# Three accumulators, deeper row buffers and split weight loads in the expert phase of a four-layer kernel

## What was changed

The number of sums becomes a constant, three: add n goes to sum n mod 3 and waits for add n-3. The third sum is zeroed in the earlier phase with the second, and the combine loads and adds three sums. The row buffers go from four to eight, with ScalarE's own stages three tiles further behind its loads. The weights of an expert come in two transfers: all 128 partitions without the last 256 columns, and 48 partitions of those last columns; the remaining 80 rows, which were zeros in DRAM, are zeroed once in SBUF by a memset, for which the first load waits. TensorE reads the slot numbers of both weight uses at the start of a step.

```diff
@@ -39,6 +39,7 @@
 WX = KD * 2 * FE + KF * D
 XT = 160
 NW = 8
+NS = 3
 ZW = 1076
 XW = D + 1 + 2 * TOPK
 FF = 1024
@@ -557,10 +558,11 @@
             for i in range(XT * XW // w):
                 sp.dma_start(slots[:, i * w:(i + 1) * w], zeros[:, :]).then_inc(zero_sem, 16)
 
-            flat_ = sum_dram[1].rearrange("(p r) d -> p (r d)", p=P)
-            for lo in range(0, flat_.shape[1], w):
-                hi = min(lo + w, flat_.shape[1])
-                sp.dma_start(flat_[:, lo:hi], zeros[:, 0:hi - lo]).then_inc(zero_sem, 16)
+            for more in sum_dram[1:]:
+                flat_ = more.rearrange("(p r) d -> p (r d)", p=P)
+                for lo in range(0, flat_.shape[1], w):
+                    hi = min(lo + w, flat_.shape[1])
+                    sp.dma_start(flat_[:, lo:hi], zeros[:, 0:hi - lo]).then_inc(zero_sem, 16)
             sp.dma_start(sum_dram[0][T:T + P, :], zeros[:, 0:D]).then_inc(zero_sem, 16)
 
         @block.tensor
@@ -1292,13 +1294,14 @@
 
 
 
-    NB = 4
+    NB = 8
     YB = 8
+    UP = YB * NS
     with ExitStack() as ctx:
         sb, ps, sem = opener(nc, ctx, "ex")
         ld_w = [sem(f"ld_w{i}") for i in range(NW)]
         ld_x = [sem(f"ld_x{i}") for i in range(NB)]
-        added = [sem(f"added{i}") for i in range(2)]
+        added = [sem(f"added{i}") for i in range(NS)]
         y_free, begun, mine_ok, part_ok, score_ok, none_ok, idx_ok = (
             sem(n) for n in ("y_free", "begun", "mine", "part", "score", "none", "idx"))
         xt_ps, xt_ok, gv_ps, sg_ok, h_ok, ht_ps, ht_ok, y_ps, y_ok, pad_ok = (
@@ -1325,20 +1328,28 @@
         def _(pool):
             pool.sem_inc(xt_ps, NB)
             pool.memset(h[:, :, FE:KF * P], 0.0).then_inc(pad_ok, 1)
-
-            def add(n, k):
-                if not (isinstance(n, int) and n < 2):
-                    pool.wait_ge(added[k % 2], 8 * (n - k % 2))
+            pool.memset(w_[:, :, WX - D:WX], 0.0).then_inc(pad_ok, 1)
+
+            def add(n, k, turns):
+
+                if not (isinstance(n, int) and n < NS):
+                    pool.wait_ge(added[k % NS], 16 * turns)
                     pool.sem_inc(y_free, 1)
                 pool.wait_ge(y_ok, n + 3)
                 pool.sem_inc(begun, 1)
-                pool.indirect_dma_start(sum_dram[k % 2], bass.IndirectOffsetOnAxis(idx[k][:, 0:1], 0), y[k][:, :], None,
-                                        compute_op=ALU.add).then_inc(added[k % 2], 16)
+                pool.indirect_dma_start(sum_dram[k % NS], bass.IndirectOffsetOnAxis(idx[k % YB][:, 0:1], 0),
+                                        y[k % YB][:, :], None, compute_op=ALU.add).then_inc(added[k % NS], 16)
 
             pool.wait_ge(zero_sem, 16 * n_zero)
-            pipeline(pool, XT, YB, (1, add))
-            for done in added:
-                pool.wait_ge(done, 8 * XT)
+            for n in range(UP):
+                add(n, n, n // NS)
+            with pool.Fori(1, XT // UP) as c:
+                for k in range(UP):
+                    add(UP * c + k, k, YB * c + k // NS)
+            for n in range(XT // UP * UP, XT):
+                add(n, n, n // NS)
+            for i, done in enumerate(added):
+                pool.wait_ge(done, 16 * len(range(i, XT, NS)))
 
         @block.sync
         def _(sp):
@@ -1350,9 +1361,11 @@
                 w = slot(sp, n)
 
                 sp.wait_ge(y_ps, n + 1)
-                sp.dma_start(w_[:, ds(w, 1), :].rearrange("p o f -> p (o f)"),
-                             w_in[ds(e, 1)].rearrange("o p f -> p (o f)"), cond=new).then_inc(ld_w[k], 16)
-
+                for part, cols in ((slice(0, P), slice(0, WX - D)), (slice(0, FE - P), slice(WX - D, WX))):
+                    sp.dma_start(w_[part, ds(w, 1), cols].rearrange("p o f -> p (o f)"),
+                                 w_in[ds(e, 1), part, cols].rearrange("o p f -> p (o f)"), cond=new).then_inc(ld_w[k], 16)
+
+            sp.wait_ge(pad_ok, 2)
             pipeline(sp, XT, NW, (0, load))
 
         @block.tensor
@@ -1366,15 +1379,23 @@
                 last.then_inc(ht_ps, 1)
 
             def x_part(n, k):
-                pe.wait_ge(ld_x[k % NB], 4 * (n - k % NB) + 16)
+                pe.wait_ge(ld_x[k % NB], 16 // NB * (n - k % NB) + 16)
                 for c in range(KD):
                     last = pe.transpose(p_x[k % 2][:, c * P:(c + 1) * P], xs[:, k % NB, c * P:(c + 1) * P],
                                         st.c("ident"))
                 last.then_inc(xt_ps, 1)
 
+            at = {}
+
+            def gv_slot(n, k):
+                at["gv"] = slot(pe, n)
+
+            def y_slot(n, k):
+                at["y"] = slot(pe, n)
+
             def gv_part(n, k):
-                w = slot(pe, n)
-                pe.wait_ge(ld_w[k], 2 * (n - k) + 16)
+                w = at["gv"]
+                pe.wait_ge(ld_w[k], 4 * (n - k) + 32)
                 pe.wait_ge(xt_ok, n + 1)
                 for c in range(KD):
                     last = pe.matmul(p_gv[k % 2][:, 0:2 * FE], xt[:, k % 2, c, :],
@@ -1383,7 +1404,7 @@
                 last.then_inc(gv_ps, 1)
 
             def y_part(n, k):
-                w = slot(pe, n)
+                w = at["y"]
                 pe.wait_ge(ht_ok, n + 1)
                 pe.wait_ge(y_ok, n + 1)
                 for c in range(KF):
@@ -1393,7 +1414,7 @@
                                      start=c == 0, stop=c == KF - 1)
                 last.then_inc(y_ps, 1)
 
-            pipeline(pe, XT, NW, (3, h_part), (0, x_part), (1, gv_part), (4, y_part))
+            pipeline(pe, XT, NW, (1, gv_slot), (4, y_slot), (3, h_part), (0, x_part), (1, gv_part), (4, y_part))
 
         @block.scalar
         def _(act):
@@ -1417,7 +1438,7 @@
                 act.activation(ht[:, k % 2], p_h[k % 2][:, 0:KF * P].rearrange("p (c t) -> p c t", c=KF),
                                ACT.Copy).then_inc(ht_ok, 1)
 
-            pipeline(act, XT, NB, (5, take_h), (2, take_x), (0, load), (3, gate))
+            pipeline(act, XT, NB, (8, take_h), (5, take_x), (0, load), (6, gate))
 
         @block.vector
         def _(dve):
@@ -1439,7 +1460,7 @@
 
 
             def match(n, k):
-                dve.wait_ge(ld_x[k % NB], 4 * (n - k % NB) + 16)
+                dve.wait_ge(ld_x[k % NB], 16 // NB * (n - k % NB) + 16)
                 dve.tensor_tensor(mine[:, k, :], xs[:, k % NB, D + 1:D + 1 + TOPK],
                                   st.c("slots")[:, ds(n, 1)].to_broadcast([P, TOPK]), ALU.is_equal).then_inc(mine_ok, 1)
 
@@ -1466,30 +1487,33 @@
     with ExitStack() as ctx:
         sb, ps, sem = opener(nc, ctx, "cb")
         y_ok, stat, agg = (sem(n) for n in ("y", "stat", "agg"))
-        ld = [[sem(f"ld{i}_{b}") for b in range(B)] for i in range(2)]
-        more = sb("more", [P, NT, D])
+        ld = [[sem(f"ld{i}_{b}") for b in range(B)] for i in range(NS)]
+        more = [sb(f"more{i}", [P, NT, D]) for i in range(1, NS)]
         stats = sb("stats", [P, NT, 6])
         block = ctx.enter_context(nc.Block())
 
         @block.sync
         def _(sp):
             for b in range(B):
-                for i, dst in enumerate((yout, more)):
+                for i, dst in enumerate((yout, *more)):
                     sp.dma_start(dst[:, b * TB:(b + 1) * TB, :],
                                  sum_dram[i][b * L:(b + 1) * L, :].rearrange("(t p) d -> p t d", p=P)
                                  ).then_inc(ld[i][b], 16)
-            for i in range(2):
+            for i in range(NS):
                 for b in range(B):
                     sp.wait_ge(ld[i][b], 16)
 
         @block.vector
         def _(dve):
             for b in range(B):
-                for i in range(2):
+                own = slice(b * TB, (b + 1) * TB)
+                dve.wait_ge(ld[0][b], 16)
+                for i in range(1, NS):
                     dve.wait_ge(ld[i][b], 16)
-                own = slice(b * TB, (b + 1) * TB)
-                dve.tensor_tensor(yout[:, own, :], yout[:, own, :], more[:, own, :], ALU.add).then_inc(y_ok, 1)
-                dve.wait_ge(y_ok, b + 1)
+                    if b + i > 1:
+                        dve.wait_ge(y_ok, (NS - 1) * b + i - 1)
+                    dve.tensor_tensor(yout[:, own, :], yout[:, own, :], more[i - 1][:, own, :], ALU.add).then_inc(y_ok, 1)
+                dve.wait_ge(y_ok, (NS - 1) * (b + 1))
                 for n in range(b * TB, (b + 1) * TB):
                     dve.bn_stats(stats[:, n, :], yout[:, n, :]).then_inc(stat, 1)
             dve.wait_ge(stat, NT)
@@ -2124,7 +2148,7 @@
 
     kvb_dram = nc.dram_tensor("kvb_dram", (T, H, KVW), F32, kind="Internal").ap()
     xs_dram = nc.dram_tensor("xs_dram", (XT * P, XW), F32, kind="Internal").ap()
-    sum_dram = [nc.dram_tensor(f"sum{i}_dram", (T + P, D), F32, kind="Internal").ap() for i in range(2)]
+    sum_dram = [nc.dram_tensor(f"sum{i}_dram", (T + P, D), F32, kind="Internal").ap() for i in range(NS)]
     with ExitStack() as ctx:
         def sb(c, name, shape, dt=F32):
```

(2 more changed lines are left out.)

## What the kernel has to compute

```python
E, K, H, F_EXP = 64, 6, 256, 176
def _swiglu(x, g, v, o):
    return jax.nn.silu(x @ g) * (x @ v) @ o
scores = softmax(x @ w_router.T)
topw, topi = top_k(scores, K)
combine = zeros((T, E)).at[arange(T)[:, None], topi].add(topw)
routed = sum over e of combine[:, e, None] * _swiglu(x, wg[e], wv[e], wo[e])
shared = _swiglu(x, swg, swv, swo)
return routed + shared
```

## Where the time went without the edit

| what | value |
|---|---|
| time, median of three runs | 1778.79 us |
| profiled execution, own time / span | 1782.81 us / 1781.1 us |
| TensorE / VectorE / ScalarE / GpSimd busy | 73% / 50% / 32% / 34% of the span |
| mean granted TensorE clock | 0.826 of full speed |
| first gate-and-value matmul / last output matmul of the expert loop starts | 665.1 us / 1110.6 us |
| indirect adds of the loop: count, mean, busy in all | 160, 1558 ns, 249.3 us |
| GpSimd idle before them, of it until an earlier add landed | 213.8 us, 145.9 us |
| TensorE idle before the row transposes until rows landed | 37.0 us |
| software DMA queue / SyncE queue / ScalarE queue, moved | 34.21 / 89.60 / 22.57 MB |

### Profiler output for the unedited kernel

How to read it: one execution, slowest core, us unless ns; L and a number is a source line. 1 busy time by engine, 2 the same in 40 slices (tenths; PEclk the granted TensorE clock), 3 DMA queues, 4 the chain that set the end, 5 groups by cost and what they waited for, 6 DMA issues and landing times. The chain is left out here.

```text
span 1781.1 us, 51701 instructions
## 1 busy us (share of the span) xinstructions
PE 1299.9 (73%) x17016; PEld 903.9 (51%) x17018; DVE 898.9 (50%) x3047; ACT 574.6 (32%) x1508; POOL 613.9 (34%) x684
## 2 busy tenths in 40 slices
PE   4764115786456629999999999077999999379994
PEld 2454115784332216666666677055666666346663
DVE  3463794657781204444444454353446456346664
ACT  3421002433421103333333333134234444423333
POOL 0010002471227744555555566244111111124443
PEclk9855556998557759999999999588589889689997
DMA  2089870000003327888888866400000000100001
GB/s 77 11 118 64 250 307 3 1 0 6 2 31 122 133 100 190 205 207 206 204 204 208 195 109 94 109 19 6 1 2 2 2 2 2 38 34 0 0 0 47
DMA packets 114512, 147.42 MB, mean 83 GB/s; under 512 B 43008, under 2 KB 94464, under 8 KB 114176
## 3 DMA queue, kind: packets, MB, share of 16 engines
q1 hardware_dynamic: 63600, 89.60, 20.2%
q0 software_dynamic: 27648, 34.21, 11.2%
q10 hardware_dynamic: 23184, 22.57, 4.6%
HBM read 138.87 MB, written 67.24 MB: 116 GB/s over the span
## 5 line engine op out<-in xcount | busy, mean ns | idle before, releaser
L1335 POOL DMA_INDIRECT sum_dram<-ex_y,ex_idx x160 | 249.3, 1558 | 213.8 <-DMA sum_dram<-ex_y,ex_idx 145.9
L1380 PE MATMUL ex_p_gv<-ex_w,ex_xt 128*128 x640 | 223.7, 472 | 22.6 <-ACT ex_xt L1407 11.4
L1391 PE MATMUL ex_p_y<-ex_w,ex_ht 128*128 x640 | 165.5, 381 | 0.1
L1380 PEld LDWEIGHTS ex_p_gv<-ex_w,ex_xt 128*128 128x128 f32 x640 | 109.9, 192 | 69.8 <-issue 35.6
L1763 ACT ACTIVATE at_pt<-at_p_r 128x256 f32<-128x256 f32 (+3 forms) x128 | 90.0, 704 | 162.6 <-PE at_p_r L1839 158.3
L1391 PEld LDWEIGHTS ex_p_y<-ex_w,ex_ht 128*128 128x128 f32 x640 | 119.2, 190 | 45.8 <-issue 12.8
L1716 POOL TENSOR_SCALAR_AFFINE_SELECT at_pt<-at_pt 128x512 f32<-128x512 f32 x64 | 40.8, 637 | 255.3 <-ACT at_pt L1763 255.3
L1839 PE MATMUL at_p_r<-at_q,ad_kt 32*128 32x128 f32 x1280 | 123.4, 327 | 0.6
L1281 POOL DMA_INDIRECT xs_dram<-dp_stg,dp_posu x96 | 93.1, 969 | 49.0 <-issue 25.0
L1839 PEld LDWEIGHTS at_p_r<-at_q,ad_kt 32*128 32x128 f32 x1280 | 96.3, 217 | 25.6 <-issue 17.5
L1412 ACT ACTIVATE ex_sg<-ex_p_gv 128x176 f32<-128x176 f32 x160 | 50.8, 318 | 158.3 <-PE ex_p_gv L1380 156.3
(11 more groups left out here) (262 smaller groups left out, 2698.5 us busy)
## 6 DMA issues: line engine op xcount, KB each, us to landing
ex_w<-in_w_x SPq DMA_DIRECT2D x160, 608.0 KB
xs_dram<-zeros SPq DMA_DIRECT2D x40, 538.0 KB, 7.6
ex_xs<-xs_dram ACTq DMA_DIRECT2D x160, 134.5 KB
kvb_dram<-kvb SPq DMA_DIRECT2D x4, 1088.0 KB
mkv<-kvb_dram SPq DMA_DIRECT2D x64, 68.0 KB
sum_dram<-ex_y,ex_idx POOLq DMA_INDIRECT x160
sum_dram<-zeros SPq DMA_DIRECT2D x4, 538.0 KB, 9.1
x_res<-in_x SPq DMA_DIRECT2D x4, 512.0 KB, 7.1
```

The lines of the kernel that those rows point to most:

```text
L1335: pool.indirect_dma_start(sum_dram[k % 2], bass.IndirectOffsetOnAxis(idx[k][:, 0:1], 0), y[k][:, :], None, compute_op=ALU.add).then_inc(ad ...
L1380: last = pe.matmul(p_gv[k % 2][:, 0:2 * FE], xt[:, k % 2, c, :], w_[:, ds(w, 1), c * 2 * FE:(c + 1) * 2 * FE].rearrange("p o f -> p (o f)" ...
L1391: last = pe.matmul(p_y[k % 2][:, 0:D], ht[:, k % 2, c, :], w_[:, ds(w, 1), own].rearrange("p o f -> p (o f)"), start=c == 0, stop=c == KF - 1)
```

## A guess before measuring

The prediction took TensorE's pace as the loop's floor, with excess from add waits, late rows and DMA load, DMA staying near 0.9 busy: 1779 - 30 (loop) + 8 (combine) + 2 (memset) = 1759 us, range 1741 to 1780 us.

## Timing with the edit

Change in run time: +4.7%.

The changed kernel takes 1865.45 us, the median of four runs (1859.14 to 1870.1), against 1781.26 us for the kernel before (1776.13 to 1787.35): a ratio of 1.0471, 95% interval 1.0427 to 1.0514. It is 84 us slower; 1759 us was predicted. The profiled execution spans 1859.2 us, 78.1 us more than before.

The account below looks back on a forecast made before the run.

Parts of the forecast that it names:

- The DMA engines, near 0.9 busy, limit the loop to 2.6 us a tile: Expert loop: with DMA staying near 0.9 busy, 2.6 us a tile was expected instead of 2.48, about 30 us gained.
- The prediction's case for a slower kernel: Expert loop: DMA engines hold it at 2.79 us a tile, combine and memset paid in full, 1789 us; slower had chance 0.09.
- Dropping 5.3 MB of zero rows takes 6% off the DMA work and so helps: Weight loads: dropping 80 zero rows of 1 KB from each of 65 loads removes 5.3 MB, 6% of a tile's bytes.
- The prediction's 36 KB a tile: Weight loads: bytes saved per tile by dropping the zero rows, about 36 KB of some 560 KB.
- GpSimd waits for earlier adds, VectorE behind it and TensorE behind VectorE; a third sum loosens this, earlier row loads remove the late ones, and the loop gains 30 us: Expert loop: a 145.9 us GpSimd wait loosens with three sums, rows read five tiles ahead; about 30 us gained.
- TensorE's floor is 2.48 us a tile, 397 us: Expert loop: TensorE's undisturbed pace, 2.48 us a tile or 397 us for 160 tiles, against 446 us taken.
- Reading the slots early is worth nearly nothing: Expert loop: reading slot registers early gains nearly nothing, as TensorE has no gap there in undisturbed tiles.
- The combine costs 8 us more, the memset 2 us: Combine: loads 6.3 MB instead of 4.2 MB plus one more addition, about 8 us; memset before first weight load, about 2 us.

## Afterwards

### Why the prediction was wrong

**The main cause, left out of the prediction.** The split of each weight load into two transfers added about half a microsecond of SyncE's own instructions to every tile, and SyncE became the engine that sets the pace of the expert loop. SyncE's step went from 2.61 us (same expert) and 2.95 us (new expert) to 3.07 and 3.62 us; 96 and 64 such steps are 526 us, and the loop measured 525.5 us against 445.5 us before. With the split alone in the old kernel the time was 1868.66 us. With no change to the transfers, but one useless register load more per tile on SyncE, it was 1866.01 us. With the split kept and the bounds checks of SyncE's register loads left out it was 1754.49 us. The prediction counted the split only by its bytes: its sum had 30 us off for the loop, 8 us on for the combine and 2 us on for the memset, and no term for the instructions that a second transfer adds on SyncE. It took the engines' waits and the DMA share, and never laid SyncE's instructions end to end. That term, put at nothing, was worth 80 us. The profile of before shows that SyncE had no slack worth half a microsecond: over 400 us of the loop, at 2.8 us a tile, it waited for a free slot for 4.5 us, 7 times.

```profile
SPq L1353 <- PE ex_p_y L1391: 4.5, 7, 1.2
```

**"The DMA engines, near 0.9 busy, limit the loop to 2.6 us a tile": wrong.** With SyncE's steps shortened, TensorE ran at 2.49 us a tile over hundreds of microseconds at a DMA share of 0.94. In the changed kernel's loop the share was only 0.72 to 0.75 between 850 and 1000 us. The prediction's case for a slower kernel was also that the DMA engines hold the loop, with 1789 us; the kernel did become slower, but by another mechanism and at 1865 us, so that case did not come true either.

**"Dropping 5.3 MB of zero rows takes 6% off the DMA work and so helps": wrong.** The bytes did fall, but bytes were not the limit. With the checks left out, the loop took 404.0 us with the split and without the zero rows, and 399.4 us with one transfer and with them. The prediction's 36 KB a tile should be 33 KB, 5.3 MB over 160 tiles; its 6% stands. The conditional skip does not help either: in the 96 tiles whose expert is not new, both transfers are skipped and the second still costs SyncE 0.58 us.

**"GpSimd waits for earlier adds, VectorE behind it and TensorE behind VectorE; a third sum loosens this, earlier row loads remove the late ones, and the loop gains 30 us": the waits went, the chain to TensorE did not show, and the size was off.** GpSimd's wait for adds fell from 145.9 us to 3.7 us in the changed kernel, and to 24.6 us with one transfer put back. Part of the first fall is the slow loop's own: with the split alone and two sums kept, the wait fell to 67.4 us. TensorE's wait for rows fell from 37.0 us to 30.2 us, and what is left is the single wait at the start of the phase. But the chain does not show at its last link. In the kernel before, between 700 and 1060 us, VectorE did wait for GpSimd, yet TensorE waited for VectorE only 0.4 us (us, times, longest; the five lines of TensorE are all it has there):

```profile
DVE ex_idx L1458 <- POOLq L1332: 138.6, 87, 3.6
```

```profile
PE ex_p_gv L1380 <- ACT ex_xt L1407: 10.9, 20, 0.8
PE ex_p_x L1371 <- DMA ex_xs<-xs_dram: 6.2, 11, 1.0
PE ex_p_gv L1380 <- issue: 3.6, 12, 0.5
PE ex_p_gv L1380 <- DMA ex_w<-in_w_x: 1.9, 2, 1.7
PE ex_p_h L1365 <- DVE ex_h L1433: 0.4, 1, 0.4
```

With the bounds checks of SyncE left out and nothing else changed, VectorE's wait for GpSimd fell to 0.2 us in this stretch, yet TensorE's three longest waits stayed within 0.2 us of what they were and the loop fell only from 445.5 to 442.1 us. In the kernel before these three were for ScalarE's copies of the transposed rows (10.9 us), for late rows (6.2 us) and, just where the slot number was read, for nothing that the profile shows (3.6 us). In the kernel with the whole change but the split, and without the bounds checks, TensorE shows no wait at all in the same stretch. With SyncE as it was, the gain of the third sum, the row buffers and the early slot reads together was mostly hidden behind SyncE: loop 445.5 to 436.5 us, and 1770.86 us in all. With the bounds checks left out on both sides it was 42.7 us of the loop, against 30 us predicted. The prediction had the source of the excess wrong where it named the adds, as far as these waits show it. What each part brings was not tried by itself; whether two sums would hold a loop of 2.5 us a tile stays open.

**"TensorE's floor is 2.48 us a tile, 397 us": right.** The loop of the fastest kernel, with the whole change but the split and without the bounds checks, took 399.4 us.

**"Reading the slots early is worth nearly nothing": not tested by itself.** The profile of before shows 3.6 us of idle time of TensorE at that place in 360 us of the loop.

**"The combine costs 8 us more, the memset 2 us": near.** From its first load's issue to its last addition the combine took 21.3 us instead of 15.6 us, 5.8 us more; the memset took 1.80 us. Since the last add was no longer queued behind others, the stretch from the last output matmul to the combine's last statistics grew by only 0.6 us. The loop began 5.5 us later, of which 3.5 us arose before the phase (GpSimd's first memset of it started at 661.97 us instead of 658.51 us). Behind the combine the kernel ran 8.0 us shorter, in code that the change does not touch; in a 50 us window 86 us later than the same window before, to match the later end of the combine, the granted clock was 0.59 of full speed instead of 0.50. What raised it there was not tried.

The Trainium skill, in "Trainium Kernel Development and Optimization", section "Key Constraints", says that DMAs from the SyncE, ScalarE and GpSimd queues share the same 16 DMA engines, so that spreading them "only saves the sequencer's issue time". No run here spread the two transfers over queues, so the saving was not tried. What the runs show is the size that issue time can have: with a useless register load and the old transfers, the loop took 527.4 us instead of 445.5 us.

### What to carry to other kernels

Where a queue computes addresses from registers, add up its instructions per step, starts to starts, before adding a transfer to it; an engine that shows no busy time and almost no waits may be saturated rather than idle, as SyncE was here. "Waits for a DMA" says nothing of the DMA until its issue time is compared with the need: here the same wait, 92.2 us of it, came from a useless register load ahead of the issue. Fewer bytes in more transfers is a good trade only if bytes were the limit, and a conditional transfer is not free when it is skipped.

### What the runs showed of the hardware

- One register load from SBUF on SyncE took 0.27 us at the median, 0.26 us at the least, and 0.58 us with its bounds check and the gaps between the instructions. The Trainium skill's page "DMA: Bandwidth & Descriptors", section "Latency and other measured facts", puts a `tensor_load` floor at about 600 ns; the single instruction measured less than half of that, the load with its check about that much, and the measurement decides.
- A weight transfer that is made occupied SyncE's issuing instruction for 0.35 us, one that is skipped for 0.09 us; with the address arithmetic ahead of it a skipped second one still took 0.58 us.
- At a DMA share of 0.94 the engines moved 215 to 218 GB/s with the split and 233 to 236 GB/s with whole rows. The share was the same although about 8% fewer bytes moved, and TensorE ran without a gap in both, so here the busy share told neither the bytes nor that the DMA engines were the limit.
